# Layer 1's output product for two tiles at a time, transposed, in rounded terms, and 121 wide products given as halves

### Which function is being tuned?

```python
# layer 1, reference, cut
h = _layernorm(x) * (1 + ca) + sa
Q, K, V = h @ Wq + bq, h @ Wk + bk, h @ Wv + bv       # 128 -> 1024 each, 16 heads of 64
Qc, Qs, Kc, Ks = relu(Q) * cosw, relu(Q) * sinw, relu(K) * cosw, relu(K) * sinw
# per token: S_cos += kc v^T, S_sin += ks v^T, z_cos += kc, z_sin += ks
num = qc @ S_cos + qs @ S_sin
den = max(sum(qc * z_cos + qs * z_sin), 1e-6)
attn = (num / den) @ Wo + bo                           # 1024 -> 128
x = x + ga * attn                                      # ga: one row of 128 for each of 4 batches
h = _layernorm(x) * (1 + cb) + sb                      # router and experts follow
```

### Which lines change?

For two tiles (a pair) at a time, the output product is computed transposed: the weights are the stationary operand and the turned outputs of two tiles, 256 columns, move. It is a split product of three runs of eight blocks: weights high by outputs high, weights low by outputs high, weights high by outputs low. The swap of halves of 64 tokens is done by the order in which the moving columns are read. ScalarE copies a step's turned outputs out of PSUM in one piece, then rounds them to the high part; GpSimd subtracts for the low part. ScalarE takes the product out of PSUM with the gate as a scale for each partition, two transposes return it, and VectorE adds both tiles. The output weights are loaded once and split in the expert phase of layer 0, and the gated copies of them are gone. GpSimd's mixing, roots and bias additions are moved by steps. Of the 512-column products of keys, values and queries, 121 are given as two of 256 columns (`HALVED` says how many in which step). Behind the steps, the last pair's output work, the last transposes and the last logits stand at other places among the expert layer's products.

```diff
@@ -253,7 +253,10 @@
         eng.wait_ge(S["gate"], n + 2)
         eng.tensor_scalar(self.size[:], self.size[:], 4.0, 0.5, ALU.mult, ALU.max).then_inc(S["gate"], 1)
         eng.wait_ge(S["gate"], n + 3)
-        eng.tensor_tensor(self.gcol[:], self.size[:], self.sign[:], ALU.mult).then_inc(S["gate"], 1)
+        eng.tensor_tensor(self.gate_column(lay), self.size[:], self.sign[:], ALU.mult).then_inc(S["gate"], 1)
+
+    def gate_column(self, lay):
+        return self.mT[1][:].rearrange("p (i j) b -> p i j b", i=2)[:, :, 2, :] if lay else self.gcol[:]
 
     def output_weights(self):
 
...
@@ -622,7 +625,7 @@
         act, S = self.act, self.S
         act.wait_ge(S["gate"], 4 * lay + 4)
         act.wait_ge(S["mod_B"], 2 * lay)
-        act.copy(self.gateB[:], self.gcol[:].unsqueeze(3).to_broadcast([P, 2, B, P])).then_inc(S["mod_wide"], 1)
+        act.copy(self.gateB[:], self.gate_column(lay).unsqueeze(3).to_broadcast([P, 2, B, P])).then_inc(S["mod_wide"], 1)
 
     def gates_kept(self, lay):
         act, S = self.act, self.S
...
@@ -1134,7 +1137,8 @@
         self.ehs = sb("e_hs", [P, NB + 1, CAP])
         self.esg = sb("e_sg", [P, CAP])
         self.gbo1 = self.rowsb[:, 0:B * D].rearrange("p (b d) -> p b d", b=B)
-        sb("e_room", [P, 1536])
+        self.raw_o = sb("raw_wo", [P, 2, HD // 2])
+        sb("e_room", [P, 512])
         self.raw_kv = sb("raw_wkv", [P, 2, HD])
         self.raw_q = sb("raw_wq", [P, 2, HD // 2])
         self.raw_gu = sb("raw_wgu", [P, 2, (MB + 1) * P])
...
@@ -1166,10 +1170,10 @@
         sp.dma_start(self.raw_kv[:], io["wkv1"]).then_inc(S["dma_raw"], 16)
         sp.dma_start(self.raw_q[:].rearrange("p h d -> p (h d)"), io["wq1"]).then_inc(S["dma_raw"], 16)
         sp.dma_start(self.raw_gu[:], io["wgu"]).then_inc(S["dma_raw"], 16)
+        sp.dma_start(self.raw_o[:].rearrange("p h (m d) -> p (h m) d", d=D),
+                     io["wo1"].rearrange("(m p) d -> p m d", p=P)).then_inc(S["dma_raw"], 16)
         sp.wait_ge(S["l0_qr"], 2 * NGRP)
         sp.wait_ge(S["l0_ou"], NGRP - RING + 1)
-        self.load_wo(0)
-        self.load_wo(1)
         sp.dma_start(self.csQ[:].rearrange("p k t -> p (k t)"), io["csq"].to_broadcast([P, 2 * T])
                      ).then_inc(S["dma_l1"], 16)
         sp.dma_start(self.Wr[:], io["wr"]).then_inc(S["dma_l1"], 16)
...
@@ -1206,8 +1210,6 @@
                 g.wait_ge(S["dma_rows1"], 16)
                 g.tensor_tensor(self.gbo1, rows(self.c["bo1"], B), self.gate[1, 2][:], ALU.mult
                                 ).then_inc(S["c_setup"], 1)
-            if e in (2, 4):
-                self.gate_out(e // 2 - 1)
         g.wait_ge(S["e_row"], E0)
         for k, (e, a) in enumerate(self.TILES):
             g.wait_ge(S["e_y"], E0 - 1 + k)
...
@@ -1405,7 +1407,7 @@
 
     def split_at(self, e, n):
 
-        return range(2 * e - 2, 2 * e) if 1 <= e <= 4 and n == 3 else ()
+        return range(2 * e - 2, 2 * e) if 1 <= e <= 5 and n == 3 else ()
 
     def l1_split(self):
 
...
@@ -1416,6 +1418,9 @@
                 for at in range(0, raw.shape[2], w):
                     cols = slice(at, at + w)
                     pieces.append((parts[0][:, i, cols], raw[:, i, cols], parts[1][:, i, cols]))
+        high, low = (w[:].rearrange("p (h m) d -> p h (m d)", h=2) for w in self.Wo)
+        for h in range(2):
+            pieces.append((high[:, h, :], self.raw_o[:, h, :], low[:, h, :]))
         return pieces
 
     def first_slots_vector(self):
...
@@ -1596,8 +1590,18 @@
         for k, (part, ws) in enumerate(((0, 0), (0, 1), (1, 0))):
             if (i, kv, part) == (0, 0, 1):
                 pe.wait_ge(S["c_hl"], 1)
-            ins = pe.matmul(self.values_bank(i) if kv else self.bank[0], hs[:, part, at:at + P], self.Wkv[ws][:, h, w], start=(k == 0), stop=(k == 2))
+            ins = self.wide_product(self.values_bank(i) if kv else self.bank[0], hs[:, part, at:at + P], self.Wkv[ws][:, h, w], k)
         ins.then_inc(S["c_V" if kv else "c_K"], 1)
+
+    def wide_product(self, out, stationary, moving, k):
+
+        widths = 2 if self.halved > 0 else 1
+        self.halved -= 1
+        w = moving.shape[-1] // widths
+        for x in range(widths):
+            ins = self.pe.matmul(out[:, x * w:(x + 1) * w], stationary, moving[:, x * w:(x + 1) * w],
+                                 start=(k == 0 and x == 0), stop=(k == 2), skip_group_check=True)
+        return ins
 
     def values_bank(self, i):
 
...
@@ -1631,8 +1635,7 @@
         for k, (ws, part) in enumerate(((0, 0), (1, 0), (0, 1))):
             if (j, part) == (0, 1):
                 pe.wait_ge(S["c_hl"], m + 2)
-            ins = pe.matmul(self.bank[2], self.Wq[ws][:, j // PH, (j % PH) * P:(j % PH + 1) * P], hs[:, part, :], start=(k == 0),
-                            stop=(k == 2))
+            ins = self.wide_product(self.bank[2], self.Wq[ws][:, j // PH, (j % PH) * P:(j % PH + 1) * P], hs[:, part, :], k)
         ins.then_inc(S["c_Q"], 1)
 
     def outputs_turned(self, i):
...
@@ -1656,7 +1659,8 @@
             pe.wait_ge(S["m_h" if up else "m_sg"], j + 1)
         else:
             pe.wait_ge(S["c_Qp"], 8 + max(8 * (i // 8) + 4 * (h + 1), min(8 * NGRP, i + (9 if i >= 8 else 8))))
-        pe.wait_ge(S["c_OTc"], i)
+        if i:
+            pe.wait_ge(S["c_OTc"], 2 * i - 1)
         if i == 0:
             pe.wait_ge(S["c_state"], 1)
         for j in range(PH):
...
@@ -1670,12 +1674,14 @@
 
 
 
-    OUTPUT_AT = {2 * n + 3: n for n in range(NT - 1)}
+    PAIRS1 = NT // 2
+    OUTPUT_AT = {4 * p + 5: p for p in range(PAIRS1 - 1)}
+    RETURN_AT = {4 * p + 6: p for p in range(PAIRS1 - 1)}
     LOGITS_AT = {8 * m + 15: m for m in range(NGRP - 1)}
 
-    def output_home(self, n):
-
-        return self.bank[1][:, 0:D] if n == NT - 1 else self.bank[4][:, 512 - D:512]
+    def output_home(self, p):
+
+        return self.bank[1] if p == self.PAIRS1 - 1 else self.bank[4]
 
     def logits_home(self, m):
 
...
@@ -1693,7 +1699,9 @@
         pe.wait_ge(S["c_Qr"], i + 1)
         pe.wait_ge(S["c_state"], 2 * i + 2)
         if i in self.OUTPUT_AT:
-            pe.wait_ge(S["c_x"], self.OUTPUT_AT[i] + 1)
+            pe.wait_ge(S["c_y"], self.OUTPUT_AT[i] + 1)
+        if i in self.RETURN_AT:
+            pe.wait_ge(S["c_x"], self.RETURN_AT[i] + 1)
         if i in self.LOGITS_AT:
             pe.wait_ge(S["c_lg"], self.LOGITS_AT[i] + 1)
         for j in range(PH):
...
@@ -1746,15 +1754,29 @@
                                     skip_group_check=True)
         ins.then_inc(S["c_I"], 1)
 
-    def output1_tensor(self, n):
-        pe, S, b = self.pe, self.S, n // TB
-        pe.wait_ge(S["c_OTc"], 2 * n + 2)
-        if n % TB == 0:
-            pe.wait_ge(S["c_Wog"], b + 1)
-        for m in range(HD // P):
-            ins = pe.matmul(self.output_home(n), self.oT1[m // PH][n % 2][:, m % PH, :], self.Wog[b % 2][:, m, :], start=(m == 0),
-                            stop=(m == HD // P - 1))
+    def output1_tensor(self, p):
+
+        pe, S, out = self.pe, self.S, self.output_home(p)[:, 0:2 * P]
+        pe.wait_ge(S["c_OTc"], 8 * p + 8)
+        for k, (ws, part) in enumerate(((0, 0), (1, 0), (0, 1))):
+            if part:
+                pe.wait_ge(S["c_OTl"], 4 * p + 4)
+            for m in range(HD // P):
+                turned = self.oT1[part][:, m, :].rearrange("p (n r t) -> p n r t", n=2, r=2)
+                if m // 2 % 2:
+                    turned = turned[:, :, ::-1, :]
+                ins = pe.matmul(out.rearrange("p (n r t) -> p n r t", n=2, r=2), self.Wo[ws][:, m, :], turned,
+                                start=(k == 0 and m == 0), stop=(k == 2 and m == HD // P - 1))
         ins.then_inc(S["c_Y"], 1)
+
+    def output_returned(self, p):
+
+        pe, S, at = self.pe, self.S, 2 * P if p == self.PAIRS1 - 1 else 0
+        pe.wait_ge(S["c_y"], p + 1)
+        for t in range(2):
+            ins = pe.transpose(self.output_home(p)[:, at + t * P:at + (t + 1) * P], self.y[:, t * P:(t + 1) * P],
+                               self.c["ident"])
+        ins.then_inc(S["c_yT"], 1)
 
     def tiles_turned(self, xn, sem, m, before):
 
...
@@ -1776,11 +1798,17 @@
                             start=True, stop=True)
         ins.then_inc(S["c_lgmm"], 1)
 
+    HALVED = (0, 0, 0, 0, 0, 0, 0, 9, 0, 0, 6, 9, 0, 2, 0, 2,
+              0, 0, 0, 0, 0, 0, 0, 7, 0, 1, 8, 9, 0, 2, 0, 2,
+              0, 0, 0, 1, 1, 1, 1, 3, 1, 1, 7, 9, 1, 1, 1, 1,
+              0, 0, 0, 1, 1, 1, 1, 7, 1, 3, 8, 9, 0, 3, 0, 0)
+
     def l1_tensor(self):
 
         pe, S = self.pe, self.S
         steps = 2 * NT
         known = lambda i: 0 <= i < steps
+        self.halved = 0
         pe.wait_ge(S["dma_l1"], 2 * 16)
         self.first_turned(0)
         self.keys_tensor(0, 0)
...
@@ -1813,6 +1841,8 @@
                 self.outputs_turned(i - 1)
             if i in self.OUTPUT_AT:
                 self.output1_tensor(self.OUTPUT_AT[i])
+            if i in self.RETURN_AT:
```

(129 more changed lines are left out.)

### What did one profiled run look like?

The page is one execution under the profiler, slowest core; times in us unless marked ns, Lnnn a source line. Parts: engine busy times, 40 slices in busy tenths (PEclk is TensorE's granted clock), DMA queues, the critical chain, the costliest instruction groups (busy, mean ns, idle before and its releaser), DMA issues.

```text
span 845.0 us, 32365 instructions
## 1 busy us (share of the span) xinstructions
PE 794.9 (94%) x13678; PEld 693.7 (82%) x13678; DVE 603.6 (71%) x1779; ACT 434.5 (51%) x942; POOL 395.0 (47%) x399
## 2 busy tenths in 40 slices
PE   6999986599997899999999999999999999999998
PEld 5777765599996688888888888889888889878887
DVE  7888886476654767575777776786867778758865
ACT  5556533445443755556556566475664554523321
POOL 4348887525464644644555656447443533500000
PEclk9999995699998999999999999999999999999999
DMA  9805141224323000000200100200000000038761
GB/s 283 279 25 198 38 129 31 71 74 136 108 68 105 25 12 4 28 3 3 53 3 3 29 3 3 55 4 3 4 3 3 4 3 4 3 81 159 149 117 39
DMA packets 67903, 49.65 MB, mean 59 GB/s; under 512 B 5343, under 2 KB 62774, under 8 KB 67376
## 3 DMA queue, kind: packets, MB, share of 16 engines
q1 hardware_dynamic: 64288, 42.41, 18.7%
q0 software_dynamic: 3328, 5.16, 1.9%
q10 hardware_dynamic: 144, 0.02, 0.0%
HBM read 33.20 MB, written 16.10 MB: 58 GB/s over the span
## 4 chain that ended last, share of the span: by engine, by line
PE 76%; POOL 7%; DVE 7%; issue 5%; ACT 3%; DMA 2%; SPq 0%; DVEq 0%; POOLq 0%; ACTq 0%
PE psum L1599 12%; PE psum L1704 7%; PE psum L1755 7%; PE psum L1729 7%; PE psum L2388 6%; PE psum L1283 6%; POOL disp L312 5%; PE psum L1634 5%; PE psum L1666 5%; PE psum L2406 4%; PE psum L1744 4%; PE psum L1646 3%; PE psum L1617 3%; PE psum L1318 3%; POOL sb_l_y L231 2%
## 5 line engine op out<-in xcount | busy, mean ns | idle before, releaser
L2287 POOL TENSOR_TENSOR sb_a_qr<-sb_h,sb_a_csq 128x512 f32<-128x512 f32 x64 | 81.0, 1287 | 92.5 <-PE psum L1729 88.6
L1599 PE MATMUL psum<-sb_wkv,sb_a_hs 128*128 128x512 f32 x384 | 122.7, 428 | 1.3 <-ACT sb_a_hs L2075 0.7
L2287 POOL TENSOR_TENSOR sb_a_qr<-sb_a_qp,sb_a_csq 128x512 f32<-128x512 f32 (+1 forms) x64 | 72.2, 1151 | 96.9 <-PE psum L1729 96.9
L1883 ACT ACTIVATE sb_a_vr<-sb_a_va,sb_consts 128x520 f32<-128x520 f32 x128 | 86.6, 726 | 14.4 <-DVE sb_a_va L2145 14.2
L312 POOL DMA_INDIRECT disp<-sb_h,sb_slot x64 | 68.2, 1065 | 27.6 <-issue 16.9
L1599 PEld LDWEIGHTS psum<-sb_wkv,sb_a_hs 128*128 128x128 f32 x384 | 63.8, 191 | 13.7 <-ACT sb_a_hs L2075 1.1
L1729 PE MATMUL psum<-sb_a_vr,sb_a_kb 64*64 64x130 f32 x1920 | 71.0, 272 | 1.2 <-issue 1.1
L1704 PE MATMUL psum<-sb_a_mid,sb_a_qr 64*64 64x65 f32 x2048 | 70.9, 218 | 0.0
L2166 DVE TENSOR_TENSOR sb_a_mid<-psum,sb_a_state 128x130 f32<-128x130 f32 x112 | 47.3, 422 | 26.6 <-PE psum L1729 26.6
L1220 POOL DMA_INDIRECT chosen<-sb_m_h3t,sb_e_row x40 | 39.3, 982 | 56.8 <-ACTq L1396 42.1
L2145 DVE TENSOR_TENSOR sb_a_va<-psum,sb_rows 128x512 f32<-128x512 f32 x64 | 44.0, 688 | 30.5 <-PE psum L1599 30.5
(11 more groups left out here) (290 smaller groups left out, 1977.7 us busy)
## 6 DMA issues: line engine op xcount, KB each, us to landing
sb_h<-turned SPq DMA_DIRECT2D x32, 256.0 KB, 5.5
sb_e_w<-in_w SPq DMA_DIRECT2D x24, 256.0 KB, 3.2
chosen<-sb_empty SPq DMA_DIRECT2D x8, 512.0 KB, 6.4
sb_a_g<-chosen SPq DMA_DIRECT2D x12, 256.0 KB, 3.3
disp<-sb_empty SPq DMA_DIRECT2D x4, 650.0 KB, 10.6
sb_e_x<-disp SPq DMA_DIRECT2D x7, 325.0 KB, 5.1
sb_a_wo<-in_wo SPq DMA_DIRECT2D x4, 512.0 KB, 4.1
out<-sb_x SPq DMA_DIRECT2D x7, 256.0 KB, 4.3
```

The lines of the kernel that those rows point to most:

```text
L1599: ins = pe.matmul(self.values_bank(i) if kv else self.bank[0], hs[:, part, at:at + P], self.Wkv[ws][:, h, w], start=(k == 0), stop=(k == 2))
L1883: ins = act.activation(self.Vr[i % 2][:, :, k, :], self.Va[i % 3][:], ACT.Copy, scale=self.c[("cos1", "sin1")[k]][:, n:n + 1])
L2287: ins = g.tensor_tensor(self.Qr[i % 2][:, k, :, t], qp, rows(self.csQ[:, k, c * P + t.start:(c + 1) * P], PH), ALU.mult)
```

### How fast was the old version?

| what | value |
|---|---|
| median of 3 runs | 843.64 us (842.84 to 846.72) |
| the profiled execution, its own time | 846.4 us |
| its span | 845.0 us |
| TensorE matmul busy | 794.9 us (94%) |
| TensorE weight load busy | 693.7 us (82%) |
| VectorE busy | 603.6 us (71%) |
| ScalarE busy | 434.5 us (51%) |
| GpSimd busy | 395.0 us (47%) |
| mean granted TensorE clock | 0.974 of full |

### Faster or slower?

Run time went up by 2.6%.

The changed kernel takes 865.67 us (863.24 to 871.49, 10 runs) against 844.08 us (842.07 to 847.73, 10 runs) for the one before: a ratio of 1.026 (95% interval 1.023 to 1.028), slower by some 22 us. The forecast was 838.

What follows compares the result with a forecast made beforehand. The prediction took TensorE to bound the kernel where the change acts: 843.6 us, less 4.3 for TensorE's sum and 1.5 for ScalarE's single copy, gave 838 us, between 830 and 847.

Steps and rivals of the forecast that it cites:

- TensorE bounds the steps, so its own time is what counts.: In the stretch of steps shown, TensorE is busy all 40.00 us of 40, while VectorE, ScalarE and GpSimd have time free.
- A pair's product and return take 3.20 us against 3.58.: Output product on TensorE: 2.98 us plus 0.22 for two transposes, 0.38 less per pair, 6.1 us less over 16 pairs.
- Halving costs 1.8 us.: On TensorE, giving 121 products of 512 columns as two of 256 costs 0.015 us each, 1.8 us in all.
- ScalarE's single copy gives 1.5 us back.: ScalarE empties the bank in one copy instead of three, so the keys' copy and scores wait less: 1.5 us gained.
- Behind the steps little moves.: In the expert layer at the end, little moves: the last pair's longer way has other products around it; no size given.
- The way named for the other side, GpSimd late with the low part: In the steps, GpSimd's late low part makes TensorE wait about 0.4 us per tile, 32 tiles: 852 us; no separate chance.
- The clock stays full: TensorE's granted clock was to stay full, as in the stretch of steps shown; no time was given for it.

### Why was the prediction wrong?

**The main cause.** The forecast was 838 us, 5.8 less than before; the kernel takes 865.67 us against 844.08, because TensorE ran out of instructions. Its stream arrives in packets of 16 KB, 256 instructions, and at the gaps TensorE went on 2.2 to 3.0 us after the packet's transfer had started. In the steps, 160 products with 64x64 weights (entries of the trace; an f32 product has two) follow each other in 2.9 us (those of 65 columns at 15 ns, 64 in 0.94 us), two instructions each, so more than a whole packet is used up in 3 us. Where a packet's end fell deep in such a run, TensorE stood still for 0.5 to 2.3 us in the middle of it. The sum of these gaps in the steps rose from 8.5 to 26.2 us, 17.7 of the 22.7 us by which the profiled span grew. That the place of the code makes such gaps, without any of the new work, was shown with the old kernel: with 128 small instructions put ahead of its steps, and nothing else, it took 892.9 us against 845.9, and the gaps in it rose from 8.4 to 50.7 us. For the changed kernel itself the share of the gaps is read from its trace: no run took them out of it. Another table of halves, chosen to lower them, left 29.3 us of gaps and took 867.0 us.

**Why the change brought more of them.** First, the place. The halved products and the new order move every block end, and the old kernel stood in a good place for its code: with the same products halved and nothing else it took 869.2 us and had 29.1 us of gaps. Second, what stands ahead of a run. The old kernel had an output product of 1.79 us in every second step, ahead of the run of small products. In a step with such a product the block ends 90 to 149 products deep in the run cost 0.05 us, in a step without one 1.2 us (the last ten products of a run aren't spared). The change gathers the output products in every fourth step, so 49 of 64 steps stand without one instead of 33, and the block ends that hit such a step deep in its run went from 4 to 19.

Of the two, only the place is shown to have cost time. Over three placements of the old kernel (as it was, moved, with halves) the gaps are 8.4, 50.7 and 29.1 us, 29 in the mean; over five of the changed one 24 to 34 us, 28 in the mean. So no run shows that gathering the products brought more gaps than another placement of the old kernel has; read so, what the change lost is mostly the good place that the old kernel happened to have. How the product spares the run (that the sequencer gets ahead of TensorE while slow products run, and asks for the next packet earlier) fits the packets' starts in the trace, but wasn't tried by itself.

Point by point:

- *"TensorE bounds the steps, so its own time is what counts."* Right, but the own time isn't the sum of the products. The step that failed is this one: I summed spacings and took the supply of instructions as free. In its place the runs showed 17.7 us more of gaps in the steps. The kernel before already had a sign of it in its chain of waits (start us, us, what; L1744 is its last run of small products), and I passed over it:

```profile
304.23 0.27 PE psum L1744 x17
304.50 0.81 issue
305.30 0.46 PE psum L1744 x15
```

- *"A pair's product and return take 3.20 us against 3.58."* Right in size: 2.87 + 0.22 = 3.09 us. Over 16 pairs that is 7.8 us less, where 6.1 had been forecast.
- *"Halving costs 1.8 us."* Three products as six took 0.71 us against 0.70 in a full queue. With halves alone in the old kernel the steps outside the gaps took 1.6 us more, 452.5 against 450.9. (The table's entries sum to 121, but only 116 products were halved, as two late steps have only six to halve.) The cost by spacing was small, as forecast; the cost by moving the code was some 20 us of gaps in the old kernel, and missing from the sum. It isn't the halves as such: the changed kernel with none of them took 871.8 us, no less than with them.
- *"ScalarE's single copy gives 1.5 us back."* Not found. Outside the gaps the steps took 450.6 us against 450.9, although the products alone are some 7 us shorter. In one step of eight the transposes of the normalised tiles now wait for ScalarE, since x of a pair is ready later and the statistics start a step later:

```profile
PEld psum L1787 <- ACT sb_a_xn L1940: 4.2, 6, 0.8
```

  Between 300 and 740 us the kernel before has no such wait for these transposes. The steps with the product and these transposes grew by 1.6 to 1.8 us where the product alone adds 1.08, some 4 us over seven of them. The remaining 3 us or so are within what halving and small shifts take, and weren't told apart.
- *"Behind the steps little moves."* It cost 4.0 us. The last pair's product and return are 1.3 us longer than the last tile's was; the rest wasn't traced to one cause, and part of it may be the place again, as the old kernel's two variants took 1.6 and 1.8 us more there than the old kernel itself.
- *The way named for the other side, GpSimd late with the low part*, gave the right direction (852 us) by the wrong cause. It assumed 0.4 us of waiting in each of 32 tiles; in the trace the output products waited for GpSimd twice in all, 0.5 us together. With these subtractions cut to 4 columns and TensorE's stream left as it was, GpSimd was busy for 70 us less and the kernel took 866.9 us.
- *"The clock stays full"* in the steps: 1.00 in both.

### What carries over to other kernels?

Look in the chain for "issue" in the middle of a run of equal small products on TensorE, and count the instructions to it: if such gaps stand at one residue modulo 256, as 19 of 22 did here, suspect instruction supply; then any edit ahead of it, a harmless one too, can move the time by several per cent (5.6% here). Before a change is judged, run the old kernel with some idle instructions ahead of the stage: the spread shows how much of the old time is a lucky place. In these traces a slow product ahead of a run of small ones let the instructions catch up for most of the run. Before such products are gathered into fewer, cheaper groups, count how many runs are left without one; that gathering itself costs more than it saves isn't shown here.

### What did the runs show of the hardware?

- TensorE's instructions come in packets of 16 KB on a DMA queue of their own (109 in the kernel before, 110 with 116 products more), about 1 us each, and at the changed kernel's gaps they were in use 2.2 to 3.0 us after the start. I hadn't expected them to show at all.
- Products with 64x64 weights and 65 columns, spread over the quadrants, follow each other at 15 ns, so 256 instructions last 1.9 us (an estimate from that spacing), less than the 2.2 us and more that a packet took from its start to use.
- 24 products of 128x128 weights and 256 columns took 2.87 us, 0.120 each; 512 columns took 0.233. Splitting 512 columns in two costs almost nothing in a full queue.
- The idle time that the profile gives understates such a gap, as it counts from the modelled end of the last product: weight loads stand 1.88 us apart where the profile says 1.50 us of idle matmul time.
